# v stored by pairs of heads, its bias added by TensorE, and the bias of the output projection moved to the last stage

**Trace summary.** How to read it: one execution, slowest core, us unless ns; L and a number is a source line. 1 busy time by engine, 2 the same in 40 slices (tenths; PEclk the granted TensorE clock), 3 DMA queues, 4 the chain that set the end, 5 groups by cost and what they waited for, 6 DMA issues and landing times. The chain is left out here.

```text
span 1810.8 us, 38056 instructions
## 1 busy us (share of the span) xinstructions
PE 1583.0 (87%) x10427; PEld 1293.1 (71%) x10427; DVE 1463.3 (81%) x3314; ACT 1283.2 (71%) x2419; POOL 898.5 (50%) x652
## 2 busy tenths in 40 slices
PE   5674299999999993676499999999999999599998
PEld 3342299999999992665377777777777777488887
DVE  3776588888888884886499999999999999456765
ACT  2586366666667662565499999999999999454553
POOL 2267400000000005773599988989989999123443
PEclk9786599999999996887799999999999999799999
DMA  2635667677776654787798888888888888111210
GB/s 64 215 134 181 243 226 240 228 226 227 235 235 227 222 178 170 242 260 234 238 280 264 260 275 254 270 266 269 264 261 275 259 257 259 54 30 41 70 39 32
DMA packets 216499, 371.30 MB, mean 205 GB/s; under 512 B 46981, under 2 KB 148294, under 8 KB 199558
## 3 DMA queue, kind: packets, MB, share of 16 engines
q1 hardware_dynamic: 210054, 353.85, 61.8%
q0 software_dynamic: 6400, 16.92, 2.7%
HBM read 301.71 MB, written 68.98 MB: 205 GB/s over the span
## 5 line engine op out<-in xcount | busy, mean ns | idle before, releaser
L1894 ACT ACTIVATE att_probs<-att_negated,att_neg_max 128x512 f32<-128x512 f32 x512 | 373.0, 729 | 21.7 <-DVE att_neg_max L1941 21.7
L1950 DVE TENSOR_TENSOR att_pT_lo<-att_pT_bank,att_pT_hi 128x512 fp32r<-128x512 f32 x512 | 351.2, 686 | 0.4 <-ACT att_pT_hi L1902 0.3
L1401 POOL DMA_INDIRECT qkv_e_row<-scratch_e_rows,kept_row_i x64 | 65.4, 1022 | 502.6 <-POOLq L1108 484.6
L1848 PE MATMUL att_pT_bank<-kept_ident,att_probs 128*128 128x128 f32 x2048 | 307.4, 273 | 0.0
L1902 ACT CAST att_pT_hi<-att_pT_bank 128x512 fp32r<-128x512 f32 x512 | 296.0, 578 | 5.5 <-PE att_pT_bank L1848 0.2
L1848 PEld LDWEIGHTS att_pT_bank<-kept_ident,att_probs 128*128 128x128 f32 x2048 | 255.3, 140 | 43.9 <-issue 0.7
L1839 PE MATMUL att_score_bank<-att_qk 128*128 128x512 f32 x512 | 241.4, 472 | 21.9 <-DMA att_qk<-scratch_qk_rows 19.8
L1860 PE MATMUL att_mix_bank<-att_pT_hi,att_v 128*33 128x512 f32 x512 | 222.1, 434 | 1.1 <-ACT att_mixed L1908 1.1
L1860 PE MATMUL att_mix_bank<-att_pT_lo,att_v 128*33 128x512 f32 x512 | 201.6, 394 | 0.0
L1202 PE MATMUL moe_down_bank<-moe_w_hi,moe_hid_hi 128*128 128x256 f32 x624 | 179.9, 288 | 0.9 <-DVE moe_hid_lo L1267 0.7
L1941 DVE CUSTOM_DVE_ANT_0 att_negated<-att_score_bank,attention_ahead_bias 128x512 f32<-128x512 f32 x256 | 175.3, 685 | 6.3 <-PE att_score_bank L1839 1.9
(11 more groups left out here) (356 smaller groups left out, 4164.5 us busy)
## 6 DMA issues: line engine op xcount, KB each, us to landing
attention_ahead_bias<-in_fside_Bx16xSxS_dram SPq DMA_DIRECT2D x64, 1024.0 KB, 5.5
att_bias<-in_fside_Bx16xSxS_dram SPq DMA_DIRECT2D x64, 1024.0 KB, 5.5
moe_w<-in_L_cond_exp_w_dram SPq DMA_DIRECT2D x58, 1024.0 KB, 7.1
att_qk<-scratch_qk_rows SPq DMA_DIRECT2D x384, 64.0 KB, 5.0
moe_ahead_w<-in_L_cond_exp_w_dram SPq DMA_DIRECT2D x20, 1024.0 KB, 5.8
scratch_e_rows<-moe_out SPq DMA_DIRECT2D x39, 256.0 KB, 2.1
scratch_v_rows<-qkv_v_parts SPq DMA_DIRECT2D x8, 1056.0 KB, 11.0
att_v<-scratch_v_rows SPq DMA_DIRECT2D x128, 66.0 KB, 4.4
```

The source lines that it names most:

```text
L1401: eng.indirect_dma_start(e_row[b % 2][j][:, t, :], None, k["e_rows"], bass.IndirectOffsetOnAxis(k["row_i"][:, at:at + 1], 0)).then_inc(don ...
L1848: last = eng.transpose(pT_bank[s % 4][:, c * P:(c + 1) * P], probs[s % 4][:, c * P:(c + 1) * P], k["ident"][:])
L1894: eng.activation(probs[s % 4][:], negated[s % 4][:], ACT.Exp, bias=neg_max[s % 4][:], scale=-1.0).then_inc(probs_ready, 1)
L1950: eng.tensor_tensor(pT_lo[j % 2][:, :, cols], pT_bank[s % 4][:].rearrange("p (c q) -> p c q", q=P), pT_hi[j][:, :, cols].bitcast(F32), ALU ...
```

**Old kernel.**

| what | value |
|---|---|
| time, median of 3 runs (lowest to highest) | 1813.98 us (1811.58 to 1823.74) |
| profiled execution: time, span | 1812.52 us, 1810.8 us |
| busy over the span: PE, DVE, ACT, POOL | 87%, 81%, 71%, 50% |
| 720 to 880 us (qkv), busy of 160 us: PE, DVE, ACT, POOL | 94.9, 110.6, 81.9, 89.8 us |
| the same stretch: granted TensorE clock, DMA share | 0.79, 0.77 |
| 900 to 1540 us (attention), busy of 640 us: PE, DVE, ACT | 640.0, 630.4, 634.6 us; clock 1.00, DMA share 0.86 |
| 1600 to 1800 us (ffn), busy of 200 us: PE, DVE, POOL | 198.9, 131.1, 76.6 us; clock 1.00 |
| `add_bv` (L1603), first and last of 16 starts | 729.7 and 863.2 us |
| PE waiting for z (L1442 for L1582), 740 to 880 us | 38.5 us in 6 waits |
| z of one row tile of 128x256 (L1582) at 799.83 us, two in a row | 0.74 us |
| starts of two matmuls of v in a row (L1463) at 804 us | 0.21 us apart |
| ScalarE's copy of two banks of PSUM (L1519) at 816.39 us | 1.18 us |
| store of v's parts of one batch, issue to landing | 11.0 us, 1056 KB |

**Computes.**

```python
x = _ln(src) * (1.0 + scale) + shift
q = (x @ Wq + bq).reshape(B, S, N_HEAD, HEAD_DIM).transpose(0, 2, 1, 3)
k = (x @ Wk + bk).reshape(B, S, N_HEAD, HEAD_DIM).transpose(0, 2, 1, 3)
v = (x @ Wv + bv).reshape(B, S, N_HEAD, HEAD_DIM).transpose(0, 2, 1, 3)
scores = jnp.einsum('bhqd,bhkd->bhqk', q / math.sqrt(HEAD_DIM), k)
scores = scores + attention_bias
scores = jnp.where(src_mask, -jnp.inf, scores.astype(jnp.float32))
probs = jax.nn.softmax(scores, axis=-1).astype(v.dtype)
ctx = jnp.einsum('bhqk,bhkd->bhqd', probs, v)
ctx = ctx.transpose(0, 2, 1, 3).reshape(B, S, D)
x = x + (ctx @ Wo + bo)
h = _ln(x) * g2 + beta2
ff = _gelu2(h @ W1 + b1) @ W2 + b2
return x + ff
```

**Change tried.**

- `v_rows` in DRAM has one row for two heads; a batch's store and each load of v in the attention stage go by pairs.
- TensorE adds bv within the accumulation of v, by two matmuls for each tile of 128 tokens: a matrix that holds ones in its first row, times the high and low parts of bv. The matrix and the parts are made once.
- ScalarE copies the high part of v straight from PSUM, in two halves, and VectorE subtracts it from PSUM to get the low part. The buffer `v`, VectorE's `add_bv` and GpSimd's `v_low` are gone.
- GpSimd no longer adds bo to x3 in `stage_qkv`; it does it in `stage_ffn`, after the load of x3. There its addition of b2 waits until z is written.

```diff
--- before.py
+++ after.py
@@ -1309,7 +1309,8 @@
         qk_hi, qk_lo = ([m.sb(f"qk_{part}{h}", [P, 4, S], F32R) for h in two] for part in ("hi", "lo"))
-        v = m.sb("v", [P, TT, D])
+        first_row = m.sb("first_row", [P, P], F32R)
+        bv_parts = [m.sb(f"bv_{part}", [P, D], F32R) for part in ("hi", "lo")]
         v_parts = [m.sb(f"v_parts{h}", [P, H, TT, VW], F32R) for h in two]
...
@@ -1337,8 +1338,10 @@
             by_token = lambda ap: ap.rearrange("p h t d -> p t h d")
-            return (by_token(v_parts[h][:, :, :, 0:HD]), by_token(v_parts[h][:, :, :, HD + 1:VW]),
-                    v[:].rearrange("p t (h d) -> p t h d", d=HD))
+            return by_token(v_parts[h][:, :, :, 0:HD]), by_token(v_parts[h][:, :, :, HD + 1:VW])
+
+        def in_bank(j):
+            return row_bank[j][:].rearrange("p (t h d) -> p t h d", h=H, d=HD)
 
@@ -1359,11 +1362,12 @@
                     eng.wait_ge(v_split, b + 1)
-                    eng.dma_start(k["v_rows"][b * H:(b + 1) * H].rearrange("h p n -> p h n"),
-                                  v_parts[b % 2][:].bitcast(F32).rearrange("p h t n -> p h (t n)")).then_inc(v_stored[b % 2], 16)
+                    eng.dma_start(k["v_rows"][b * H // 2:(b + 1) * H // 2].rearrange("g p n -> p g n"),
+                                  v_parts[b % 2][:].bitcast(F32).rearrange("p (g u) t n -> p g (u t n)", u=2)
+                                  ).then_inc(v_stored[b % 2], 16)
 
                 def store_x3(b):
-                    eng.wait_ge(x3_ready, b + 1)
+                    eng.wait_ge(x3_sb, b + 2)
                     eng.dma_start(tokens(k["x3"][b]), x3[b % 2][:]).then_inc(x3_stored[b % 2], 16)
@@ -1405,17 +1409,6 @@
 
-                def v_low(b):
-                    eng.wait_ge(v_high, b + 1)
-                    hi, lo, whole = v_views(b % 2)
-                    eng.tensor_tensor(lo, whole, hi.bitcast(F32), ALU.subtract).then_inc(v_split, 1)
-
-                def add_bo(b):
-                    eng.wait_ge(x3_sb, b + 2)
-                    eng.tensor_tensor(x3[b % 2][:], x3[b % 2][:], k["bo"][:].unsqueeze(1).to_broadcast([P, TT, D]), ALU.add
-                                      ).then_inc(x3_ready, 1)
-
-                half = TT // 2
                 gather(0, range(TT))
@@ -1425,13 +1418,7 @@
                     if b + 3 < B:
-                        gather(b + 3, range(half))
-                    if b > 0:
-                        add_bo(b - 1)
-                    if b + 3 < B:
-                        gather(b + 3, range(half, TT))
-                    v_low(b)
-                add_bo(B - 1)
+                        gather(b + 3, range(TT))
 
@@ -1454,6 +1441,13 @@
 
+                def add_bv(t):
+
+                    for n, part in enumerate(bv_parts):
+                        last = eng.matmul(row_bank[t // 2][:, t % 2 * D:(t % 2 + 1) * D], first_row[:], part[:], start=False,
+                                          stop=(n == 1))
+                    return last
+
                 def values(b):
@@ -1461,11 +1455,12 @@
                                 last = eng.matmul(row_bank[t // 2][:, t % 2 * D:(t % 2 + 1) * D], xt[b % 2][:, c, rows],
-                                                  wt[2][:, c, :], start=(c == 0 and q == 0), stop=(c == DC - 1 and q == 2))
+                                                  wt[2][:, c, :], start=(c == 0 and q == 0), stop=False)
+                        last = add_bv(t)
                     last.then_inc(v_ps, 1)
 
                 def x_back(b):
-                    eng.wait_ge(v_added, b + 1)
+                    eng.wait_ge(v_split, b + 1)
                     for t in range(TT):
@@ -1474,6 +1469,7 @@
                 eng.sem_inc(x3_sb, 1)
+                eng.wait_ge(set_once, 1)
                 transposes(0)
@@ -1521,9 +1517,10 @@
                     eng.wait_ge(v_stored[b % 2], 16 * (b // 2 + 1))
-                    eng.wait_ge(v_added, b + 1)
-                    hi, _, whole = v_views(b % 2)
-                    eng.copy(hi, whole).then_inc(v_high, 1)
+                    eng.wait_ge(v_ps, b + 1)
+                    hi, _ = v_views(b % 2)
+                    for j in two:
+                        eng.copy(hi[:, j * TT // 2:(j + 1) * TT // 2], in_bank(j)).then_inc(v_high, 1)
 
...
@@ -1594,23 +1591,27 @@
 
-                def add_bv(b):
-                    if b > 0:
-                        eng.wait_ge(v_split, b)
-                    eng.wait_ge(v_ps, b + 1)
+                def split_v(b):
+                    hi, lo = v_views(b % 2)
                     for j in two:
                         rows = slice(j * TT // 2, (j + 1) * TT // 2)
-                        last = eng.tensor_tensor(v[:, rows, :], row_bank[j][:].rearrange("p (t d) -> p t d", d=D),
-                                                 k["bv"][:].unsqueeze(1).to_broadcast([P, TT // 2, D]), ALU.add)
-                    last.then_inc(v_added, 1)
+                        eng.wait_ge(v_high, 2 * b + j + 1)
+                        last = eng.tensor_tensor(lo[:, rows], in_bank(j), hi[:, rows].bitcast(F32), ALU.subtract)
+                    last.then_inc(v_split, 1)
 
                 step = Chain(eng, dve)
+                eng.memset(z[:, 0, 0:P], 0.0)
+                eng.memset(z[0:1, 1, 0:P], 1.0)
                 step(eng.memset(ones[:], 1.0))
                 eng.tensor_scalar(bias[:, 0:DC], k["bq"][:], HD ** -0.5, None, ALU.mult)
                 eng.tensor_copy(bias[:, DC:2 * DC], k["bk"][:])
                 for h in two:
                     last = eng.tensor_copy(v_parts[h][:, :, :, HD], ones[:].rearrange("p (h t) -> p h t", t=TT))
                 step(last)
+                step(eng.tensor_copy(first_row[:], z[:, 0, 0:P]))
+                eng.tensor_copy(first_row[0:1, :], z[0:1, 1, 0:P])
+                step(eng.tensor_copy(bv_parts[0][:], k["bv"][:]))
+                step(eng.tensor_tensor(bv_parts[1][:], k["bv"][:], bv_parts[0][:].bitcast(F32), ALU.subtract))
                 eng.sem_inc(set_once, 1)
...
@@ -1660,7 +1661,7 @@
         qk = [m.sb(f"qk{j}", [P, 2, S]) for j in heads]
-        v = [m.sb(f"v{j}", [P, TT, VW]) for j in heads]
+        v = [m.sb(f"v{g}", [P, 2, TT, VW]) for g in range(2)]
         mask = [k["first_mask"], m.sb("mask1", [P, TT, S], BF16)]
...
@@ -1713,9 +1715,9 @@
 
-                def load_v(head, j):
-                    eng.dma_start(v[j][:], k["v_rows"][ds(head, 1)].rearrange("o p (t n) -> (o p) t n", n=VW)
-                                  ).then_inc(v_loaded[j], 16)
+                def load_v(it, g):
+                    eng.dma_start(v[g][:], k["v_rows"][ds(2 * it + g, 1)].rearrange("o p (u t n) -> (o p) u t n", u=2, n=VW)
+                                  ).then_inc(v_loaded[g], 16)
 
@@ -1733,10 +1735,14 @@
 
-                        if new and (old or j >= 2) and (more or j < 2):
-                            eng.wait_ge(mix_ps, G * it + j - 1)
+                        if j == 1 and new and old:
+                            eng.wait_ge(mix_ps, G * it)
                             eng.sem_inc(passed_sp, 1)
-                            load_v(it * G + j + 2, (j + 2) % G)
+                            load_v(it, 1)
+                        if j == 3 and new and more:
+                            eng.wait_ge(mix_ps, G * it + 2)
+                            eng.sem_inc(passed_sp, 1)
+                            load_v(it + 1, 0)
                         if j == 2 and old:
@@ -1755,7 +1761,8 @@
                     load(j, j, with_bias=(j >= len(k["first_bias"])))
-                    load_v(j, j)
+                    if j % 2 == 1:
+                        load_v(0, j // 2)
                 load_mask(1, 1)
@@ -1851,13 +1858,13 @@
                     if part == 0:
-                        eng.wait_ge(v_loaded[j], 16 * (it + 1))
+                        eng.wait_ge(v_loaded[j // 2], 16 * (it + 1))
                         eng.wait_ge(pT_split, U * it + (j + 1) * TT)
                         if old or j >= 1:
                             eng.wait_ge(mix_sb, G * it + j)
                     for c in range(TT)[part * TT // 2:(part + 1) * TT // 2]:
                         for n, pT in enumerate((pT_hi[j], pT_lo[j % 2])):
-                            last = eng.matmul(mix_bank[0:VW, :], v[j][:, c, :].bitcast(F32R), pT[:, c, :],
+                            last = eng.matmul(mix_bank[0:VW, :], v[j // 2][:, j % 2, c, :].bitcast(F32R), pT[:, c, :],
                                               start=(c == 0 and n == 0), stop=(c == TT - 1 and n == 1))
...
@@ -2185,10 +2193,17 @@
             def _(eng):
+                def add_bo(b, i, h):
+                    eng.wait_ge(x3_loaded[h], 16 * (i + 1))
+                    eng.sem_inc(passed_pool, 1)
+                    eng.tensor_tensor(x3[h][:], x3[h][:], k["bo"][:].unsqueeze(1).to_broadcast([P, TT, D]), ALU.add
+                                      ).then_inc(x3_ready, 1)
+
                 def norm_and_base(b, h):
```

(19 more changed lines are left out.)

**After the run.** The kernel now needs 1.5% more time.

The change made the kernel slower: 1840.39 us, median of 4 runs (1839.10 to 1846.66), against 1813.50 us for the kernel before (also 4 runs); the ratio is 1.0148, 95% interval 1.0118 to 1.0178.

What follows compares the result with a forecast made beforehand. A loop through VectorE was taken to bound the qkv stage, TensorE the last. Gains of 14 us (qkv loop), 1 to 2 (its end) and 2 (first z), less up to 1 for set-up, made about -17: 1797 us, range 1786 to 1809.

Steps and rivals of the forecast that it cites:

- In the last stage TensorE is busy 198.9 of 200 us, so GpSimd's added work hides.: Last stage: TensorE fills the time, so the bo addition moved to GpSimd there was claimed to cost nothing.
- no change: Attention stage: filled by TensorE, VectorE and ScalarE, not by the loads of v, so its time was to stay.
- Net 4 - 2.3 = 1.7, with z's share about 2 us a batch, 14 us over seven.: Qkv loop: 4 us a batch from ended VectorE stretching, less 2.3 for bv matmuls and waiting on ScalarE's copy; z adds a little.
- 1 to 2 us net: End of qkv stage: v's low part on GpSimd, 2.2 us, leaves the chain to the last store; 1 to 2 us gained.
- 2 us saved: Last stage: the first z, 3.40 us with the b2 addition beside it, falls to 1.5.
- The strongest way to the other side: Qkv stage: stretching comes from gathers or DMA traffic that stay, while 2.3 us are added to each of eight batches: 1832 us.

**Why the prediction was wrong.**

The forecast was a gain, from 1814 to 1797 us with at most 1809; it came to 1840.4 us, slower by 1.5%. The main cause is shown: GpSimd's addition of bo in the last stage, where it slows VectorE's work for TensorE. With it left out the kernel took 1823.7 us, 16.7 less. The second cause is the store of v by pairs of heads: with single heads again, 1826.9 us, 13.5 less. With both edits, 1809.0 us.

- **"In the last stage TensorE is busy 198.9 of 200 us, so GpSimd's added work hides."** This step failed, and it was the dearest. That TensorE was full said only that nobody kept it waiting yet. GpSimd had idle time, but the addition was put at once behind the rotation, beside the subtractions by which VectorE makes the low parts of `hid`, the output of the first feed-forward layer; four of these grew from 5.46 to 7.70 us, and the subtraction behind them (the low part of the turned heads), which TensorE needs for the output projection, came too late. TensorE then waited 13.5 us in six batches, up to 2.3 us each, and the part from the first z to the end grew from 234.6 to 251.3 us. Besides the waits there is the clock: from 1600 to 1800 us it was granted at 1.00 (2.4 GHz) before and at 0.97 on average after; behind four of the six waits it dropped, to a mean of 0.66 to 0.79 over 5 us, between the levels of 1.2 and 2.4 GHz. A batch took 28.1 us before, 30.0 after where the clock stayed at 1.00, and 31.4 to 31.8 where it dropped: near 12 us of the loss are the waits and 6 us the clock. With bo left out no such wait and no drop from 1600 to 1800 us was left. The prediction had used the very effect, GpSimd stretching VectorE, as its gain in the earlier stage, and did not follow the moved work to its new place.
- **The store of v by pairs had no term.** Only the loads were looked at, and for them "no change" was right (attention 695.4 us before, 695.3 after). The stores cost 13 us: the DMA engines moved only 64 to 180 GB/s for some 8 us behind a store of v (116 to 187 before), and attention began 9.9 us later although computing had ended sooner. With single heads again 7.0 us came back in the loop over the batches and 6.4 us between the last root and attention. With the pairs put into the kernel before alone it took 1825.9 us against 1812.6. With pairs in DRAM but two stores a batch, the part from the first root to the attention stage fell from 184.1 to 169.9 us.
- **"Net 4 - 2.3 = 1.7, with z's share about 2 us a batch, 14 us over seven."** The mechanism was right: the stretched operations fell from 1094 to 480 ns and from 1581 to 693 ns, and the period from 19.6 to 16.8 us, 2.8 us against the 2 forecast (which had counted all seven batches alike; the first of them gained nothing and the second 1.0 us). It held only for the first batches. What was missing is a term for the transfers. Then VectorE waited 13.4 us for x, because each load of x is issued behind a batch's stores of q, k and x3 in the one queue of SyncE, which has 3616 KB of stores a batch (eight of 256 KB, 1056 and 512 KB); these then set the pace. Of this wait 5.2 us stayed with single heads, where the stage kept 3.4 us of the 14. The DMA share of 0.77 in the profile before looked like room; it hid that q's and k's stores keep only about half of the engines busy.
- **At the end of the qkv stage, "1 to 2 us net"**, from the low part of v leaving GpSimd. The last low part was ready 7 us sooner (867.4 us before, 860.1 after), but its store stood behind nine others and was issued at 877.5 us, 17 us after its data were there, and 8 us later than before.
- **The first z of the last stage, "2 us saved".** Right: 3.40 us became 1.38. Putting the b2 addition beside z again made the part from the first z to the end 2.0 us longer, 251.3 to 253.3 us.
- **The strongest way to the other side**, stretching by gathers or DMA traffic with TensorE's added matmuls on the path, named 1832 us. It was wrong too: gathers and traffic stayed and the stretching went.

Open: why one store with 1056-byte packets slows the q and k stores behind it. The packets' size is what the runs point at: single heads in one DMA, and pairs in two DMAs, both have packets of 528 bytes and both were fast, so neither the number of DMAs nor the place in DRAM does it by itself. What the larger packets do in the DMA engines is not shown. Not run either is the addition of bo at another point of the last stage, as in the 9 us in which GpSimd stands idle before each root.

**What to carry to other kernels.**

Work moved off one engine's critical path into another stage is priced there by what runs beside it, not by the idle time of its engine: look which VectorE operation it will overlap and who waits for the one after. Where a loop is made faster, add up the issue queue of its loads and stores per iteration before counting the gain, and look at the DMA share slice by slice; a mean of 0.77 can be half of the time at one half. A change of a transfer's packets should be tried alone, fewer and larger ones can be slower.

**What the runs showed of the hardware.**

GpSimd stretches only some of VectorE's operations. Subtractions with both inputs in SBUF and the sums were stretched while GpSimd worked on whole tiles (xT's low part took 1.58 us on average, and 0.69 without). The attention stage shows the other kind: there GpSimd adds masks to whole tiles, 574.7 us busy of 640, and VectorE's subtraction with one input in PSUM takes 686 ns on average over 494 of them (kernel before, 900 to 1540 us; then one place of its timeline):

```profile
L1950 DVE TENSOR_TENSOR att_pT_lo<-att_pT_bank,att_pT_hi 128x512 fp32r<-128x512 f32 x494 | 339.0, 686 | 0.0
1003.84 8.20 POOL L1786 TENSOR_TENSOR attention_ahead_bias<-attention_ahead_bias,att_mask 128x2048 f32<-128x2048 f32 x2
1004.84 0.69 DVE L1950 TENSOR_TENSOR att_pT_lo<-att_pT_bank,att_pT_hi 128x512 fp32r<-128x512 f32 x1
```

The page "SBUF — State Buffer" of the Trainium skill, section "Who interferes with whom", says that a VectorE instruction with two SBUF inputs contends with a GpSimd instruction that reads SBUF, and one with at most one SBUF input outside the two-port modes does not; these numbers agree. The scaling z = (x - mean) * rstd, which reads one tensor from SBUF, was stretched too: 922 ns on average with the b2 addition beside it, 410 ns without.

A store of 1056 KB with 1056-byte packets took longer to land than one with 528-byte packets, and held up the stores behind it more, although there were half as many packets: 14.5 against 13.0 us to landing (medians) with bv on TensorE, where the qkv part took 184.1 against 170.7 us, and 13.5 against 11.0 us in the kernel before.
